# One wait and one signal for each of four banks of maxima in an attention kernel

### Which function is being tuned?

```python
q = apply_rope((x @ Wq.T).reshape(b, t, H, D).transpose(0, 2, 1, 3))
k = apply_rope((x @ Wk.T)[:, None]); v = (x @ Wv.T)[:, None]
scores = einsum('bhqd,bokd->bhqk', q, k) * D ** -0.5
probs = softmax(where(causal, scores, -inf), axis=-1)
attn = einsum('bhqk,bokd->bhqd', probs, v) ... @ Wo.T
x = layernorm(x + attn)
x = layernorm(x + experts(x))      # shared expert + top 2 of 8
```

### What was edited?

`maxima` waited once for the read of the last bank of the unit before, and signalled once, after its last matmul. It now waits ahead of each bank's first matmul for the read of that bank alone, and signals after each bank's last matmul: in a unit on the diagonal that is the bank's mask matmul. `largest` waits for each bank's own signal. The order of the matmuls stays. The signal now counts four per unit, and the one other place that waits for it, a load of queries on GpSimd, multiplies by `MX`.

```diff
-            MX = 1
+            MX = MBANKS
...
-                    if m >= 1:
-                        pe.wait_ge(s_read, MBANKS * (m - 1) + banks[-1] + 1)
                     diag = k + w == tile(g) * P + P
                     for i in range(n):
                         for j in banks:
+                            if i == 0 and m >= 1:
+
+                                pe.wait_ge(s_read, MBANKS * (m - 1) + j + 1)
                             rows = slice(j * D, (j + 1) * D)
                             mm = nc.tensor.matmul(psum[:, max_bank(j), i * w:(i + 1) * w], qm[r][rows, h + i, cols],
                                                   km[batch(g) % 2][rows, k:k + w],
                                                   start=(i == 0 or not diag), stop=not diag)
+                            if i == n - 1 and not diag:
+                                mm.then_inc(s_mx, 1)
                     if diag:
                         for j in banks:
                             o = psum[:, max_bank(j), :].rearrange("p (i w) -> p i w", w=w)
-                            mm = nc.tensor.matmul(o[:, :, w - P:w], identb[:, :], mask_q[:, 0:n, :],
-                                                  start=False, stop=True)
-                    mm.then_inc(s_mx, 1)
+                            nc.tensor.matmul(o[:, :, w - P:w], identb[:, :], mask_q[:, 0:n, :],
+                                             start=False, stop=True).then_inc(s_mx, 1)
...
                 def largest(m):
                     g, c, k, w, h, n = units[m]
                     for j in range(HG):
-                        dve.wait_ge(s_mx, m + 1)
+                        dve.wait_ge(s_mx, MBANKS * m + j + 1)
```

### Where does the old version spend its time?

One profiled execution on the slowest core, in us unless ns is written; L12 is line 12 of the kernel. 1 busy time (PEld: TensorE's weight loads), 2 busy tenths in 40 slices (PEclk: granted clock), 3 DMA queues, 4 the chain that ended last, 5 costly groups with the idle time before them and its releaser, 6 DMA issues. The chain is left out here.

```text
span 4783.1 us, 74380 instructions
## 1 busy us (share of the span) xinstructions
PE 4383.3 (92%) x25547; PEld 2627.2 (55%) x25637; DVE 2587.2 (54%) x4264; ACT 1949.3 (41%) x3508; POOL 1942.4 (41%) x1367
## 2 busy tenths in 40 slices
PE   6776889999999999999998995989999999998999
PEld 5652223333333333333333554868888888877888
DVE  4336777778786888788772554312222222212777
ACT  1113446666665666666663111112222222222554
POOL 0003456666676677666673002621111111111555
PEclk9887889999999999999999997999999999999999
DMA  4454212233132332232213445221113211134555
GB/s 163 165 168 109 78 46 69 75 101 90 57 89 76 98 86 76 64 99 71 62 55 98 167 165 192 61 100 58 61 57 110 105 58 61 57 137 170 179 183 171
DMA packets 237609, 488.31 MB, mean 102 GB/s; under 512 B 27901, under 2 KB 97406, under 8 KB 233934
## 3 DMA queue, kind: packets, MB, share of 16 engines
q1 hardware_dynamic: 187698, 323.44, 19.2%
q0 software_dynamic: 49696, 161.96, 13.0%
HBM read 303.60 MB, written 181.18 MB: 101 GB/s over the span
## 5 line engine op out<-in xcount | busy, mean ns | idle before, releaser
L707 DVE TENSOR_REDUCE mparts<-psum 128x1 f32<-128x512 f32 (+2 forms) x2176 | 1347.8, 681 | 476.7 <-PE psum L584 282.6
L464 POOL TENSOR_TENSOR both<-probs 128x1024 f32<-128x1024 f32 x512 | 1218.2, 2400 | 745.4 <-ACT probs L656 744.5
L656 ACT ACTIVATE probs<-psum 128x512 f32<-128x512 f32 x2176 | 1187.9, 595 | 791.3 <-PE psum L557 588.8
L557 PE MATMUL psum<-qs,ks 97*128 97x512 f32 x2176 | 875.8, 475 | 15.7 <-DMA qs<-mrow 8.8
L557 PEld LDWEIGHTS psum<-qs,ks 97*128 97x128 f32 x2176 | 353.1, 194 | 708.2 <-ACT probs L656 562.5
L921 PE MATMUL psum<-wbuf,e_xh 128*128 x2176 | 641.5, 376 | 42.6 <-issue 41.1
L600 PE MATMUL psum<-probs,vs 128*32 128x512 f32 x4352 | 602.7, 627 | 1.8 <-ACT o_t L671 1.6
L921 PEld LDWEIGHTS psum<-wbuf,e_xh 128*128 128x128 f32 x2176 | 406.0, 190 | 99.8 <-issue 60.1
L1000 DVE SCALAR_TENSOR_TENSOR e_h<-psum,rlist,e_g 128x448 f32<-128x448 f32 x136 | 93.0, 684 | 675.9 <-ACT e_g L962 675.9
L1540 POOL COPY idx<-rlist 128x1 int32 x136 | 24.8, 183 | 956.0 <-PE psum L912 952.1
L584 PE MATMUL psum<-km,qm 32*128 32x512 f32 (+2 forms) x2816 | 289.8, 439 | 126.1 <-DVE mparts L707 109.9
(11 more groups left out here) (183 smaller groups left out, 5402.9 us busy)
## 6 DMA issues: line engine op xcount, KB each, us to landing
wbuf<-w_dram SPq DMA_DIRECT2D x20, 2816.0 KB, 13.1
qs<-q_dram POOLq DMA_DIRECT2D x96, 512.0 KB, 7.0
r_dram<-y SPq DMA_DIRECT2D x136, 256.0 KB, 2.0
raw<-in_w_all SPq DMA_DIRECT2D x64, 396.0 KB, 4.0
w_dram<-whi SPq DMA_DIRECT2D x64, 396.0 KB, 2.4
w_dram<-wlo SPq DMA_DIRECT2D x64, 396.0 KB, 3.2
xt<-in_x_t POOLq DMA_DIRECT2D x16, 1024.0 KB, 7.3
q_dram<-qhi SPq DMA_DIRECT2D x64, 256.0 KB, 2.1
```

The costliest lines, as they stand in the source:

```text
L464: pool.tensor_tensor(both[:, k % 2, u:u + 2, :], probs[:, a % RING, u:u + 2, :], probs[:, b % RING, u:u + 2, :], ALU.add).then_inc(s_both, 1)
L557: mm = nc.tensor.matmul(o, ks[batch(g) % 2][:, j * P:(j + 1) * P], qs[r][:, u * HG:(u + 1) * HG, column(g):column(g) + P], start=True, sto ...
L656: nc.scalar.activation(probs[:, p % RING, u, :], psum[:, score_bank(n), :], ACT.Exp, scale=SCALE).then_inc(s_ex, 1)
L707: nc.vector.reduce_max(mparts[:, g % MB, j, h:h + n, c], psum[:, max_bank(j), :].rearrange("p (h w) -> p h w", w=w), axis=AX.X).then_inc(s ...
```

### What were the times without the change?

| | |
|---|---|
| time, median of 3 runs | 4787.49 us (4785.18 to 4787.62) |
| the profiled execution's own time | 4784.89 us |
| its span in the trace | 4783.1 us |
| mean granted TensorE clock | 0.954 of full speed |
| attention | from about 373 to about 2520 us |
| busy from 1500 to 1700 us (200 us) | TensorE 189.60, VectorE 164.08, ScalarE 123.17, GpSimd 130.43 |
| line 584, matmuls of the maxima | 289.8 us busy; TensorE idle before them 126.1 us, of which 109.9 until a reduction of line 707 |
| line 707, reductions of the maxima | 2176 of them, 681 ns each, 1347.8 us busy; VectorE idle before them 476.7 us |

### Faster or slower?

Run time stayed within half a per cent, down by 0.29%.

| | before | changed |
|---|---|---|
| time, median of 7 runs | 4787.16 us (4775.97 to 4788.57) | 4770.51 us (4763.18 to 4779.16) |
| ratio to before, 95% interval | | 0.9971 (0.9958 to 0.9984) |
| span of the profiled execution | 4783.1 us | 4777.5 us |
| mean granted TensorE clock in it | 0.954 | 0.957 |

What follows compares the result with a forecast made beforehand. The prediction took TensorE to set the pace in the steady stretch. Its gains, 16 x 0.2 for doubled periods plus 8 x 0.5 for leading units, sum to about 7 us, giving 4780 us, range 4755 to 4818.

Steps and rivals of the forecast that it cites:

- the steady periods: Most of the 544 units: TensorE starts maxima 0.66 us after scores anyway, so finer waits remove no TensorE time.
- the lead: About eight units running ahead of all periods: VectorE's earlier start wins an estimated 0.5 us in each.
- units back to back: Doubled periods and leading units: the last bank must still be read, 2.48 us of reductions stay, only the earlier start wins.
- Its way to a slower kernel: Three added waits per unit in TensorE's queue, 0.02 us each, cost 33 us: 4813 us; slower by over 0.2%, chance 0.25.
- The step: Most of TensorE's stalls on reductions, 76.3 us in 55 places, 109.9 us with the lead, belong to units issued back to back.
- VectorE's slack: In most units VectorE only starts some tenths of its 0.57 us lag sooner, and it has slack.
- A term that was mis-sized: Doubled periods among the first 64: the earlier start wins 0.2 us in each of 16.

### Why was the prediction right about the steady periods and the lead, and put the gain at half its size?

**The main cause.** The change made the kernel faster by 0.29% (ratio 0.9971, 0.9958 to 0.9984), about 14 us. In the traces 10.2 us come from three places, the ends of the first three batches, and 4.4 us from the units ahead of the first period. Both come from the earlier signals. At the three places VectorE's normalisation (two inputs in SBUF) and GpSimd's subtraction of weights met. Before, the subtraction came first by 0.07 us and the normalisation took 2.40 us instead of 0.69; the next reductions were late, TensorE stalled 1.80 us, and behind two of the three stalls it ran at half clock, 1.2 of 2.4 GHz, for 3.4 us, which cost 1.5 us more. With a signal for each bank VectorE starts its reductions 0.17 us sooner in these units, the normalisation comes first, and the stall is gone. With the subtraction moved away and nothing else changed, the stretch around the first place took 25.40 instead of 28.63 us; with the changed kernel made to collide again, by about half a microsecond of extra work ahead of the normalisation, the three stretches took 26.42 to 27.97 instead of 24.71 us. A smaller part, 0.53 us at each place, has nothing to do with the collision: a unit on the diagonal with four parts in each bank has its reductions start 0.65 us sooner, and a stall of 0.46 us behind it is gone.

**What was right.** The prediction said that the wait costs TensorE nothing in the steady periods, because it starts the maxima 0.66 us behind the scores whether VectorE has long finished or not. The spacing is 0.67 us after the change. It said that for units back to back the last bank still has to be read, so that only VectorE's earlier start is won. A period with two units shows it: 3.53 us from the first unit to the sums before, 3.51 us after, although the idle time shown ahead of its second unit fell from 2.59 to 0.78 us. It gave 0.5 us for each of eight leading units, 4 us; there are seven, and that stretch went from 28.23 to 23.80 us, with the signals alone to 24.33 us. Its way to a slower kernel, a price of 0.02 us for each added wait, 33 us, did not come: with the waits alone the kernel took 1.0004 times the time before (0.9991 to 1.0018), so there is no price of that size.

**Where it failed.** The step was that most of TensorE's stalls on the reductions, 76.3 us in 55 places between 560 and 2480 us and 109.9 us in all, belong to units issued back to back, where only tenths can be won; the others got no term in the sum. Of the 76.3 us only 26.2 us in nine places are such units (of the 109.9 us about 58 us, the leading units with them). Behind the first 64 periods, with one unit to a period, lie 48.6 us in 45 places. Thirty-nine of these, 41.9 us, won next to nothing, as the last bank came no sooner: a period with a stall of 1.49 us took 4.89 us before and after. The other six, three stalls of 1.80 us and three of 0.46 us at the ends of batches, went entirely, and with the half clock behind two of them gave 10.2 us. They were neither looked at one by one nor put into the sum, which so came to 7 us instead of 14 or 15. The cause of the 1.80 us was not the unit's own reductions but an instruction of VectorE ahead of them that had been held up by GpSimd; that of the 0.46 us was a signal sent only after the last of four mask matmuls. The step held that VectorE's slack makes an earlier start worthless in ordinary periods; at these places a start 0.17 us earlier was worth 1.9 to 3.4 us.

**A term that was mis-sized.** For 16 periods with two units (there are 15) the prediction had 0.2 us each, 3.2 us. In plain units the four matmuls run side by side and are shown to end within hundredths of each other, so the first bank's signal comes hardly earlier than the last: in a period with two units VectorE starts 0.54 us behind the first matmul instead of 0.56, and the gain there is 0.02 us. Only diagonal units, whose mask matmuls end one behind the other, have an earlier first bank: 0.17 us with one part in a bank, 0.65 us with four. That the forecast of 4780 us lies within 10 us of the measured 4770.51 us is so in part luck: 3.2 of its 7 us came to nothing, and 10.2 us came from places that its sum did not have.

**Which half of the change did it.** With the signals alone, and TensorE's one wait as before, the ratio was 0.9975 (0.9964 to 0.9987), the stretches at the ends of the batches took 24.71 us and the leading stretch 24.33 us. With the waits alone nothing was won. The idle time of TensorE ahead of the maxima says the opposite: 126.1 us before, 113.7 with the signals alone, 51.6 with the waits alone. With the finer waits the matmuls run one after another, each as its bank comes free, instead of side by side, so that idle time is shown as busy: 289.8 us before and 359.5 us after for the same 2816 matmuls. The Trainium skill, Perfetto Trace Analysis, section Tensor Engine Instruction, says that the end of a matmul is estimated in the profile and not observed; the traces fit that, with 439 ns before and 440 after for one of them, but no run here shows a true end.

**The collision.** Where the normalisation is held it ends about half a microsecond behind the subtraction (with three small reciprocals ahead of it at 968.61 against 968.06 us, with 0.69 us for it alone), and where the subtraction is held it takes 2.38 instead of 1.93 us. The Trainium skill, SBUF — State Buffer, section Who interferes with whom, says that a VectorE instruction with two inputs in SBUF contends with a GpSimd instruction that reads SBUF, and that issue order decides who is held. The traces agree in that one of the two waits for the other, as the figures ahead of this show; that the start shown does not always tell which comes first is taken up below. The collision is not peculiar to the three places: the normalisation takes over 0.8 us at 54 of the 64 tiles before and at 50 after, most of them beside an addition on GpSimd. But the change turned the order of normalisation and subtraction round at these three tiles and at no other.

### What carries over to other kernels?

Idle time of an engine ahead of a group of matmuls is not what finer waits can win: follow the time to the next group, which cannot start before the last part of this one. Look at the few long stalls of a total one by one; a stall that ends with a reduction may begin with another instruction, held up by a third engine. A signal sent tenths earlier can be worth more than its tenths where it decides which of two engines comes first; such a gain rests on an order in time and should be settled by the program, not left to hundredths of a microsecond.

### What did the runs show of the hardware?

The start that the profile shows does not always tell who comes first. GpSimd's subtraction won where it was shown 0.07 us ahead of the normalisation behind a reciprocal of 0.94 us, and 0.42 us ahead behind three short ones. It lost with the two starts equal, and behind a write of VectorE even where it was shown 0.06 or 0.20 us ahead; in the last case it took 2.58 us, 0.65 us over its usual 1.93. Whether the write itself held it was not tried, and stays open. The ends tell the order better. At all eleven tiles of the kernel before where the subtraction started first, by 0.07 to 1.15 us, the normalisation ended 0.55 us behind it; where the normalisation came first, with a write or without, the subtraction ended 1.74 to 1.78 us behind the normalisation.
